# Sums ahead of the feed-forward pieces on VectorE, output product ahead of the hidden rows' transposes on TensorE

## The diff under test

On VectorE, in odd steps, the sums of the exponentials of the step before and their inverse are issued ahead of part 0; before, the sums stood behind part 0 and the inverse behind part 1 and the routing pieces. The two steps after the last scores (s of 8 and more) have the inverse there too. On TensorE, in even steps, the product with Wo is issued ahead of slot 2, which transposes the quantised hidden rows of the feed-forward; before, it stood behind. No instruction is added or taken away.

```diff
                 turn_probs(n, s, first)
+                if s % 2 == 0:
+                    output(s, G, prev, lay, first)
                 if f["s"] == 2:
                     slot(**f)
-                if s % 2 == 0:
-                    output(s, G, prev, lay, first)
...
-                part(0)
-
                 if has_sums and s % 2 == 1:
                     exp_sums(n, p4, before)
+                if has_sums and (s % 2 == 1 or s >= STEPS):
+                    invert_sums(n, p4, before)
+                part(0)
                 part(1)
                 for u, t in routes(n):
                     route(u, t)
                 if n == LIST_AT:
                     early_list()
-                if has_sums and (s % 2 == 1 or s >= STEPS):
-                    invert_sums(n, p4, before)
                 part(2)
```

## The program it belongs to

```python
x = x + L0_xattn(ctx, layernorm(x), ctx)          # 16 heads of 64, causal softmax
x = x + L0_ffn(layernorm(x))                      # fp4_linear(silu(fp4_linear(x, w_gate)) * fp4_linear(x, w_up), w_down)
x = x + L1_xattn(layernorm(x), ctx)               # 16 heads; softmax over keys 0..76 plus softmax over keys 77..127
x = x + L1_ffn(layernorm(x))                      # router, top 2 of 8 experts
# one softmax attention:
attn = softmax(einsum('bqhd,bkhd->bhqk', q, k) * scale)
out = einsum('bhqk,bkhd->bqhd', attn, v).reshape(B, S, H * HD) @ Wo
# fp4: x / (max|x| of 16 / 6), rounded to the grid 0, .5, 1, 1.5, 2, 3, 4, 6, and scaled back
```

## Where the time went without the edit

| what | value |
|---|---|
| median of 3 runs | 657.05 us (653.37 to 659.48) |
| the profiled execution's own time | 657.31 us |
| its span | 655.6 us |
| TensorE busy | 597.7 us (91%) |
| VectorE busy | 491.4 us (75%) |
| ScalarE busy | 463.1 us (71%) |
| GpSimd busy | 306.5 us (47%) |
| chain that ended last, by engine | PE 53%, DVE 14%, ACT 12%, issue 11%, POOL 6% |

### Profiler output for the unedited kernel

How to read it: one execution, slowest core, us unless ns; L and a number is a source line. 1 busy time by engine, 2 the same in 40 slices (tenths; PEclk the granted TensorE clock), 3 DMA queues, 4 the chain that set the end, 5 groups by cost and what they waited for, 6 DMA issues and landing times.

```text
span 655.6 us, 16401 instructions
## 1 busy us (share of the span) xinstructions
PE 597.7 (91%) x5665; PEld 551.7 (84%) x5665; DVE 491.4 (75%) x1255; ACT 463.1 (71%) x1347; POOL 306.5 (47%) x444
## 2 busy tenths in 40 slices
PE   5898999999999999999989999999998989979990
PEld 5787889888888889999988989899897878969990
DVE  5589887697887978879799796886665755655654
ACT  5987999888888886666766766677665363646762
POOL 4275354443434444353544452545166574456550
PEclk9999999999999999999999999999999797999995
DMA  9800000000000000337774020000000032112215
GB/s 214 275 2 1 1 2 1 1 3 1 1 2 2 2 17 2 130 65 130 130 131 95 1 81 2 1 1 2 1 18 29 22 105 59 54 55 65 77 50 197
DMA packets 49626, 33.33 MB, mean 51 GB/s; under 512 B 9524, under 2 KB 46104, under 8 KB 49544
## 3 DMA queue, kind: packets, MB, share of 16 engines
q1 hardware_dynamic: 47272, 27.61, 17.5%
q0 software_dynamic: 2272, 4.67, 2.1%
HBM read 17.64 MB, written 14.63 MB: 49 GB/s over the span
## 4 chain that ended last, share of the span: by engine, by line
PE 53%; DVE 14%; ACT 12%; issue 11%; POOL 6%; DMA 2%; another core or an unknown queue 1%; SPq 0%; DVEq 0%; POOLq 0%; ACTq 0%
PE ps_j L646 6%; PE ps_t L799 5%; PE ps_h L833 5%; PE ps_s L861 5%; PE ps_h L815 5%; PE ph L1826 4%; ACT scores L1082 4%; PE ps_j L404 4%; PE py L1837 4%; POOL probs L1640 3%; PE ps_j L406 3%; PE ps_j L405 3%; PE pf L733 2%; PE pf L676 2%; DVE scores L1346 2%
## 5 line engine op out<-in xcount | busy, mean ns | idle before, releaser
L1640 POOL TENSOR_TENSOR probs<-scores,rsums 128x308 f32<-128x308 f32 (+1 forms) x192 | 150.8, 800 | 183.1 <-DVE rsums L1382 182.8
L1045 ACT ACTIVATE probsT<-ps_t 128x512 f32<-128x512 f32 x128 | 76.2, 595 | 54.1 <-PE ps_t L799 53.4
L1082 ACT ACTIVATE scores<-scores,neg_max 128x128 f32<-128x128 f32 x256 | 91.6, 397 | 5.8 <-DVE neg_max L1352 5.8
L799 PE MATMUL ps_t<-ident,probs 128*128 128x128 f32 x512 | 78.2, 275 | 9.6 <-POOL probs L1640 9.5
L1374 DVE TENSOR_REDUCE sums<-scores 128x4 f32<-128x308 f32 (+2 forms) x156 | 66.1, 458 | 25.8 <-ACT scores L1086 22.5
L815 PE MATMUL ps_h<-probsT,V 128*64 128x128 f32 x1024 | 70.5, 280 | 5.6 <-ACT probsT L1045 2.7
L799 PEld LDWEIGHTS ps_t<-ident,probs 128*128 128x128 f32 x512 | 59.0, 141 | 13.7 <-POOL probs L1640 12.6
L833 PE MATMUL ps_h<-Wo,headsT 128*128 128x128 f32 x512 | 69.0, 279 | 0.7 <-ACT headsT L1038 0.7
L815 PEld LDWEIGHTS ps_h<-probsT,V 128*64 128x64 f32 x1024 | 55.2, 138 | 14.5 <-ACT probsT L1045 5.5
L833 PEld LDWEIGHTS ps_h<-Wo,headsT 128*128 128x128 f32 x512 | 63.0, 194 | 1.5 <-ACT headsT L1038 1.4
L861 PE MATMUL ps_s<-KT,QT 64*128 64x128 f32 x800 | 59.0, 288 | 0.8 <-ACT KT L927 0.8
(11 more groups left out here) (248 smaller groups left out, 1632.2 us busy)
## 6 DMA issues: line engine op xcount, KB each, us to landing
xs_scratch<-xs SPq DMA_DIRECT2D x8, 1032.0 KB, 8.2
xt<-xs_scratch SPq DMA_DIRECT2D x39, 64.5 KB
w1b<-in_L_ffn_w_dram SPq DMA_DIRECT2D x1, 2048.0 KB, 9.2
big_raw<-in_L_ffn_w_dram SPq DMA_DIRECT2D x8, 256.0 KB
ysum<-y_scratch SPq DMA_DIRECT2D x4, 512.0 KB, 5.4
Wo<-in_L_xattn_Wo_dram SPq DMA_DIRECT2D x2, 512.0 KB, 4.5
out_dram<-x_sb SPq DMA_DIRECT2D x4, 256.0 KB, 2.3
x_sb<-in_x_dram SPq DMA_DIRECT2D x3, 256.0 KB, 9.5
```

The source lines that it names most:

```text
L799: ins = nc.tensor.transpose(ps_pT[:, j * S:(j + 1) * S], probs[s % 2][:, j, :], ident[:, :])
L1045: nc.scalar.activation(probsT[(s - 2) % 4][:, :, :].rearrange("p h s -> p (h s)"), ps_pT[:, :], ACT.Copy).then_inc(SS["pT_copied"], 1)
L1082: ins = nc.scalar.activation(scores[s % 4][:, j, :], scores[s % 4][:, j, :], ACT.Exp, bias=neg_max[:, 0, s % 4, j:j + 1], **total)
L1640: ins = nc.gpsimd.tensor_tensor(probs[(s - 1) % 2][:, :, k0:k1], scores[r][:, :, k0:k1], rsums[:, r, i, :].rearrange("p (h a) -> p h a", a ...
```

## A guess before measuring

The prediction took TensorE to bound the kernel. About 6 us and 1.5 us fewer waits, 7.5 us at most, less 3.5 us for VectorE's earlier wait, gave 4 us less: 653 us, range 643 to 662 us.

## Measured

The edit cost 1.1% of the run time.

The changed kernel takes 663.78 us (median of 11 runs, 662.24 to 669.48) against 657.05 us before (median of 11, 653.37 to 662.27): ratio 1.0106, 95% interval 1.0073 to 1.0139. It is 6.7 us slower.

The account below looks back on a forecast made before the run.

Parts of the forecast that it names:

- TensorE sets the pace, and its waits are what can be given back: Layers 0 and 1: TensorE, busy 103.29 of 110 us in one stretch, bounds the time; only its waits can shrink.
- About 6 us less waiting for the probabilities: TensorE's transposes of probabilities: half their 12.6 us wait for GpSimd's product goes, as only even steps hang on the moved inverse.
- 1.5 us from the hidden rows' transposes behind the output product: TensorE's hidden rows' transposes: of their 2.8 us wait for VectorE's last quantising product, 1.5 us is covered.
- VectorE meets the exponentials earlier, 3.5 us to take back: VectorE, odd steps: wait for exponentials comes before part 0 and grows; later feed-forward pieces and masks cost 3.5 us.
- The case against: VectorE idles half a microsecond more in most odd steps, TensorE waits: about 664 us; slower by over 1% had chance 0.17.
- No work is added: Whole change: no work is added or removed, so only TensorE's waits can be given back.

## Looking back

### Why the prediction was wrong

It forecast 653 us, 4 us faster, within 643 to 662; 663.8 us was measured, 6.7 us slower. The main cause: in slot 4 the centring of the feed-forward's output stands in part 0, and ScalarE squares it ahead of everything else in that step. With sums and inverse in front of it, ScalarE waited 17.1 us for it in eight steps in place of 9.1. With that one piece, two instructions in eight steps, put ahead of the sums again, and all else as changed, the kernel took 659.5 us: 4.3 us of the 6.7. (A slot is the feed-forward's share of a step, part 0 the first of VectorE's four portions of it.)

- *TensorE sets the pace, and its waits are what can be given back.* The first part stood: with TensorE's work unchanged, its waits for ScalarE's copies of the probabilities went from 5.5 to 11.3 us. The change could also make waits, and it did.
- *About 6 us less waiting for the probabilities.* The mechanism was right, the size was not: 12.6 us became 9.5. In the early groups, before the first centring of the feed-forward's output, the changed kernel's trace gained 2.2 us on the kernel before.
- *1.5 us from the hidden rows' transposes behind the output product.* This was zero. The two are never in the same step: slot 2 falls in odd steps, the product with Wo in even ones, and TensorE's instructions are the same 5665 in the same order. A count of the slots by step would have told it.
- *VectorE meets the exponentials earlier, 3.5 us to take back.* The failed step. It named late feed-forward pieces and masks, but took their price from VectorE's own wait, and that grew by only 2.2 us in layer 0. It did not ask who waits for the pieces that are put back, and ScalarE does: the centring alone cost 4.3 us, more than the whole term. With only the sums ahead and the inverse in its old place, the kernel was 2.7 us slower, with ScalarE's wait at 14.9 us. The case against, late masks and feed-forward results at 664 us, was held for the unlikely one and had the size, in part by luck. Late results it had right: besides the centring, ScalarE's exponentials waited 9.1 us for the maxima in place of 5.8, and 14.4 us for layer 1's shifted scores in place of 9.1. But VectorE did not idle half a microsecond more in most odd steps, and it was ScalarE that waited first, TensorE behind it.
- *No work is added.* In instructions that is so, in time it is not: VectorE was busy 14.4 us longer. Operations of 187 to 488 ns that used to run before GpSimd's product now came up beside it and waited for its end. With part 0 first again, and sums and inverse behind it, ahead of VectorE's second portion, the kernel was 2.9 us slower with ScalarE's wait for the centring as before, so there is a second loss. It goes with these collisions in the trace (1035 ns in place of 488 for the sum that rounds to the 4-bit grid), but that they are its cause is not shown. With the centring first and three of the colliding operations reading their constant from PSUM it took 658.2 us, ratio 1.0011 (0.9977 to 1.0045); the last 1.3 us of that gain lie within the uncertainty.

### What to carry to other kernels

Before moving a piece of work forward in an engine's order, list what stands behind it there, and who waits for each of these pieces: an engine that takes its instructions in order passes one late operand on to everything behind it. A change that releases another engine earlier also sets what that engine now runs beside; ask what the two share. Where a schedule has a period, write down which pieces can be in one step at all before pricing their order.

### What the runs showed of the hardware

- A tiny operation can wait as long as a large one: a VectorE operation on 44 elements a row took 1.05 us in the run with part 0 first and sums and inverse right behind it, beside a product of GpSimd of 1.04 us, and 187 ns in the mean of the kernel before.

```profile
177.46 1.04 POOL L1639 TENSOR_TENSOR probs<-scores,rsums 128x512 f32<-128x512 f32 x1 [4.43 <-DVE rsums L1382]
177.49 1.05 DVE L1151 TENSOR_SCALAR q_scale<-q_scale 128x44 f32<-128x44 f32 x1
```

- A form that is slower alone can be the quicker one beside GpSimd: the magic factor (256 elements a row) with its constant in PSUM takes 421 ns in the mean of eight, against 283 ns with an immediate when nothing is in its way, and 953 ns in the changed kernel. The Trainium skill's page VectorE: DVE Perf Modes, section Why PSUM operands drop a tier, says that an operand in PSUM keeps a 32-bit operation at one element a cycle; the 421 ns against 283 ns for the same 256 elements are in line with it. They do not show that PSUM is what does it, as the same instruction with both inputs in SBUF, the centring, takes 0.42 us on this shape too.
